# A graph network's attention passes on one core: the one-hot columns renewed group by group, the rows weighed one group behind

## The chip, the cores and the metric

The kernel runs on one core of one Trainium2 chip. The metric is the device time of one execution in microseconds (us), given as the median of several runs. Engines are named as the profile names them: PE is TensorE, PEld its weight loads, DVE VectorE, ACT ScalarE, POOL GpSimd, SP SyncE; a q behind a name (ACTq, SPq, POOLq) is that engine's sequencer, where DMAs are issued.

## The reference, cut to what matters

Four graph layers run one after the other over 3125 nodes and 103125 edges, sorted by destination. The last of them holds two attention convolutions (`g1`, `g2`), and the change is in these:

```
def gat_conv(x, src, dst, edge_attr, W, att_src, att_dst, W_edge, att_edge, bias):
    h = (x @ W).reshape(n, HEADS, C)
    ...
    alpha = jax.nn.leaky_relu(a_src[src] + a_dst[dst] + a_edge, 0.2)
    m = jax.lax.stop_gradient(jax.ops.segment_max(alpha, dst, n))
    alpha = jnp.exp(alpha - m[dst])
    s = jax.ops.segment_sum(alpha, dst, n)
    alpha = alpha / (s[dst] + 1e-16)
    out = jax.ops.segment_sum(alpha[:, :, None] * h[src], dst, n)
    return out.reshape(n, H) + bias
```

What the changed code computes is the last sum: each edge's row of `h` (128 values, four heads of 32) times its weight of each head, added up by destination node.

## The kernel before

Edges are cut into 806 tiles of 128. Nodes are cut into 25 buckets of 128. A tile that reaches into a second bucket is worked twice, so a pass goes over 832 items, taken as 208 groups of four (`GROUP`), 16 items to a turn (`RING`), 52 turns (`TURNS`). Four groups of a turn (`QUADS`) have four places each in the buffers `rows` (the edges' rows) and `hot` (the one-hot columns that say which node of the bucket an edge goes to).

For each of the two attention convolutions these engines work at the same time:

- **POOL** gathers the source rows of every tile from DRAM, one indirect DMA per tile (`gather_tiles`, written by the helper's line 594), in groups of four tiles into four slots of `tile_ring`. The first 296 tiles (`PROB_AT`) come ahead of the gathers of the weights, and 512 behind them. Before it fills a slot again it waits for `tile_out` of the slot. After the last tile it issues 25 gathers `gat<-run_d,nodei`, which bring the segments' sums (`seg_rows`).
- **SP** writes each gathered group out to DRAM, to `rows_d` (`spill`, line 544), as soon as its four tiles have landed.
- **ACT** loads the rows of a group back into `rows` (`load_rows`), with one DMA where the group lies in one bucket (line 1341), and four where it doesn't (line 1350). It waits for the tiles' spill and for PE to be done with the group four back (`item_done`).
- **DVE** makes the one-hot columns of a group (`group_heads`, line 1585: one 128x512 comparison) and weighs the rows of a group (`weigh`, line 1600: one 128x512 product in place, after `load_in`).
- **PE** multiplies columns and rows of a group, eight records of line 786, and adds into PSUM by bucket. It waits for `item_ready`, which `weigh` raises, and raises `item_done`.

The order on DVE is set by `group_step`: in step k it does `heads` for group k and `weigh` for the group that is the lag behind. In the kernel before the lag is two groups, and DVE waits for `item_done` only at even groups, for both groups whose columns it will write over. When the last item is done (`passed`), and `seg_rows` has landed, DVE goes on with line 1976. An execution holds 416 `weigh` and 416 `heads` of the two passes; 208 further instructions of line 1585 belong to another layer's loop, which the change leaves alone.

Of the kernel before, what the change touches and what calls it, by code (L numbers as in the profile page):

```python
# [48 lines left out]
RING = 16  # L49
TURNS = -(-ITEMS // RING)  # L50
ITEMS_RUN = TURNS * RING
# [20 lines left out]
GROUP = 4  # L72
# [29 lines left out]
def gnn_kernel(nc, io, out):  # L102
    with ExitStack() as ctx:
# [5 lines left out]
        def S(name):  # L109

            if name not in sems:
                sems[name] = ctx.enter_context(nc.semaphore(name))
            return sems[name]
# [88 lines left out]
        def cut(a, k):  # L202
            return a.rearrange("p (a b) -> p a b", b=k)
# [89 lines left out]
        HALF = RING // 2  # L293
# [43 lines left out]
        def group_step(i, g, parts, first=False):  # L337

            for part, lag in parts:
                if g >= lag:  # L340
                    part(i, i * QUADS + (g - lag), g - lag)
                elif not first:
                    part(i - 1, i * QUADS + (g - lag), g - lag + QUADS)
# [9 lines left out]
        def hold(eng, sem, val):  # L353


            eng.wait_ge(sem, val)
            eng.sem_inc(S("holds"), 1)
# [1015 lines left out]
        def _(dve):  # L1373
# [9 lines left out]
            def wide(a, k):  # L1383

                return a.unsqueeze(2).to_broadcast([P, a.shape[1], k])
# [170 lines left out]
            def passed(m):  # L1556
                dve.wait_ge(S("item_done"), RING + (m + 1) * ITEMS_RUN)
# [25 lines left out]
            def group_heads(k, g):  # L1583

                return vec.tensor_tensor(cut(hot[:, g * GROUP * P:(g + 1) * GROUP * P], P),  # L1585
                                         iota[:].unsqueeze(1).to_broadcast([P, GROUP, P]),
                                         wide(dloc[:, bass.ds(k * GROUP, GROUP)], P), ALU.is_equal)

            def weighted_pass(n, m):
                def heads(i, k, g):  # L1590
                    if g % 2 == 0:

                        hold(dve, S("item_done"), i * RING + (m * ITEMS_RUN + g * GROUP + HALF))
                    group_heads(k, g)

                def weigh(i, k, g):

                    group = rows[:, g * GROUP * P:(g + 1) * GROUP * P]
                    dve.wait_ge(S(f"load_in{g}"), i * (16 * GROUP) + 16 * GROUP * (n * TURNS + 1))
                    vec.tensor_tensor(cut(group, C), cut(group, C), wide(pT[:, bass.ds(k * (4 * GROUP), 4 * GROUP)], C),  # L1600
                                      ALU.mult).then_inc(S("item_ready"), 1)

                parts = [(heads, 0), (weigh, 2)]
                for g in range(QUADS):
                    group_step(0, g, parts, first=True)
                with dve.Fori(1, TURNS) as i:
                    for g in range(QUADS):
                        group_step(i, g, parts)
                for g in range(2):
                    group_step(TURNS, g, parts[1:])  # L1610
                passed(m)

            def norm(xs, n, ready=None):
# [161 lines left out]
            parts = [(tw_relu, 0), (messages, 2), (add_up, 4), (heads, 0)]  # L1775
# [135 lines left out]
            for g in range(2):  # L1911
# [60 lines left out]
                dve.wait_ge(S("columns_ps"), g + 2)  # L1972
                item_columns(pT, g + 2)
                weighted_pass(1 + g, g)
                dve.wait_ge(S("seg_rows"), 16 * BUCKETS * (g + 1))
                link(vec.tensor_scalar(cnt, has, 1.0, BIG, ALU.subtract, ALU.mult))
# [123 lines left out]
```

## Time and profile before

| | us |
|---|---|
| median of 3 runs | 5241.47 (5235.33 to 5245.68) |
| the profiled execution | 5244.31 |
| its span in the trace | 5242.4 |
| first attention pass, first `weigh` to last product | 3219 to 3889 |
| second attention pass | 4467 to 5138 |

Over the whole span PE is busy 68%, DVE 59%, POOL 54%, ACT 18%. These are averages over stages with different limits: in the attention passes POOL is busy about 77%, and has work all the time. The profile's rows on the passes stand in the section ahead of the prediction, in numbered groups. "issue" in front of an instruction is time in which its engine waited for nothing that the trace shows. Windows are given in microseconds from the span's start.

### The profile page before, as it was taken

How to read it: one execution, taken by the hardware profiler on the slowest of the kernel's cores; microseconds unless marked ns; L12 is line 12 of the kernel's file. 1: busy time of each engine (PE TensorE's matmuls, PEld its weight loads, DVE VectorE, ACT ScalarE, POOL GpSimd, SP SyncE). 2: the span in 40 equal slices, each digit the busy share in tenths (PEclk: the TensorE clock that was granted, in tenths of full speed). 3: DMA queues.
4: the chain of work that ended last, by engine and by line, in shares of the span. 5: the costliest groups of instructions: out<-in, count | busy, mean ns of one | idle time of the engine just before them, and what ended most of it. 6: DMA issues, size and time to landing. Idle time of an engine off the chain costs nothing.

```text
span 5242.4 us, 95241 instructions
## 1 busy us (share of the span) xinstructions
PE 3539.8 (68%) x22615; PEld 2676.4 (51%) x22616; DVE 3088.3 (59%) x7043; ACT 963.8 (18%) x1878; POOL 2815.6 (54%) x2858
## 2 busy tenths in 40 slices
PE   0666699999799999999675623666445650666645
PEld 0555444555577777777355513555435540555534
DVE  4999701211488888888449975444336996444424
ACT  0344400100244444444012200000002210000001
POOL 2000132000477777777037777777754777777771
PEclk9998999999799999999776655666556665666656
DMA  2200021000222222222114555666532564666651
GB/s 58 28 0 0 8 54 56 1 1 1 91 73 73 74 75 74 75 76 73 56 40 92 108 140 170 190 190 192 165 95 49 108 139 133 185 189 190 188 154 33
DMA packets 560305, 484.59 MB, mean 92 GB/s; under 512 B 190977, under 2 KB 467337, under 8 KB 557756
## 3 DMA queue, kind: packets, MB, share of 16 engines
q0 software_dynamic: 85264, 172.48, 13.7%
q1 hardware_dynamic: 396012, 172.96, 12.5%
q10 hardware_dynamic: 78912, 137.73, 8.5%
q8 instruction: 55, 0.90, 0.1%
q14 instruction: 62, 0.51, 0.0%
HBM read 337.28 MB, written 145.62 MB: 92 GB/s over the span
## 4 chain that ended last, share of the span: by engine, by line
POOL 42%; PE 24%; issue 18%; DVE 6%; DMA 2%; ACT 1%; SPq 1%; DVEq 1%; POOLq 0%; ACTq 0%; PEldq 0%
POOL mem L594 29%; POOL rings L594 12%; PE ps L826 9%; PE ps L816 3%; PE ps L703 2%; DVE rings L1513 1%; PE ps L990 1%; PE ps L732 1%; PE ps L738 1%; DVE mem L1511 1%; PE ps L726 1%; POOL gat L594 1%; DMA mem<-tab,srcI 1%; POOL seg_d L682 1%; PE ps L973 1%
## 5 line engine op out<-in xcount | busy, mean ns | idle before, releaser
L594 POOL DMA_INDIRECT mem<-tab,srcI x1616 | 1662.9, 1029 | 492.5 <-issue 487.6
L786 PE MATMUL ps<-rings 128*128 128x128 f32 x3328 | 787.6, 408 | 550.1 <-DVE rings L1600 476.2
L594 POOL DMA_INDIRECT rings<-tab,srcI x832 | 854.4, 1027 | 302.9 <-issue 249.9
L786 PEld LDWEIGHTS ps<-rings 128*128 128x128 f32 x3328 | 670.7, 298 | 667.1 <-issue 666.9
L1585 DVE TENSOR_TENSOR rings<-iota,dloc 128x512 f32<-128x512 f32 x624 | 428.7, 688 | 643.8 <-PE ps L786 636.1
L826 PE MATMUL ps<-mem 128*128 128x512 fp8e4 (+1 forms) x2450 | 482.5, 360 | 23.4 <-ACT mem L1203 14.5
L816 PE MATMUL ps<-rings,mem 128*128 128x128 bf16 x4160 | 313.9, 235 | 161.3 <-DVE rings L1513 122.2
L990 PE MATMUL ps<-mem,rings 128*128 128x256 f32 x1664 | 415.7, 393 | 2.5 <-DVE mem L1736 2.5
L1600 DVE TENSOR_TENSOR rings<-rings,mem 128x512 f32<-128x512 f32 x416 | 286.8, 690 | 164.0 <-DMA rings<-rows_d 163.6
L816 PEld LDWEIGHTS ps<-rings,mem 128*128 128x128 bf16 x4160 | 265.1, 105 | 210.2 <-DVE rings L1513 190.0
L826 PEld LDWEIGHTS ps<-mem 128*128 128x128 bf16 x2450 | 226.8, 99 | 274.5 <-issue 18.1
L616 POOL CAST mem<-mem 128x208 bf16<-128x208 f32 (+2 forms) x54 | 22.8, 423 | 640.0 <-issue 489.5
L1511 DVE TENSOR_SCALAR mem<-mem 128x640 bf16<-128x640 f16 x832 | 314.6, 378 | 24.7 <-PE ps L816 23.7
L990 PEld LDWEIGHTS ps<-mem,rings 128*128 128x128 f32 x1664 | 303.5, 192 | 37.8 <-issue 2.9
L1080 PE MATMUL ps<-mem 128*128 128x100 bf16 x3276 | 266.1, 272 | 64.5 <-DVE mem L1867 64.5
L1080 PEld LDWEIGHTS ps<-mem 128*128 128x128 bf16 x3276 | 252.1, 137 | 81.5 <-issue 63.2
L1026 PEld LDWEIGHTS ps<-attw,mem 128*128 128x128 f32 x1664 | 218.4, 193 | 119.4 <-issue 119.3
L1361 ACT ACTIVATE gat<-gat 128x100 f32<-128x100 f32 x2 | 0.6, 286 | 1445.9 <-DVE gat L1980 1445.9
L1513 DVE TENSOR_SCALAR rings<-mem,dloc 128x128 bf16<-128x128 f16 x832 | 254.2, 306 | 0.0
L1068 PE MATMUL ps<-mem 128*128 128x128 bf16 x1092 | 109.5, 275 | 197.3 <-DVE mem L1853 197.3
L973 PE MATMUL ps<-weights,mem 100*128 100x128 f32 x1664 | 242.2, 289 | 0.0
L594 POOL DMA_INDIRECT mem<-in_ea_rows,item_i x7 | 6.7, 951 | 437.8 <-DVEq L1669 436.0
(327 smaller groups left out, 5315.7 us busy)
## 6 DMA issues: line engine op xcount, KB each, us to landing
rows_d<-mem SPq DMA_DIRECT2D x404, 256.0 KB
rings<-rows_d ACTq DMA_DIRECT2D x376, 256.0 KB
mem<-tab,srcI POOLq DMA_INDIRECT x1616
mem<-ea_d SPq DMA_DIRECT2D x188, 90.0 KB
rings<-tab,srcI POOLq DMA_INDIRECT x832
rings<-rows_d ACTq DMA_DIRECT2D x160, 64.0 KB
run_d<-mem ACTq DMA_DIRECT2D x3, 3224.0 KB, 11.6
mem<-seg_d ACTq DMA_DIRECT2D x2, 3224.0 KB, 13.0
```

The lines of the kernel that those rows point to most:

```text
L594: pool.indirect_dma_start(dst, None, table, bass.IndirectOffsetOnAxis(index, 0)).then_inc(S(sem), 16)
L786: return pe.matmul(ps[:, bass.ds(place, P)], hot[:, u * P:(u + 1) * P], rows[:, u * P:(u + 1) * P], start=False, stop=False, skip_group_ch ...
L816: last = pe.matmul(packed_sum[:, k * P:(k + 1) * P], src_hot[:, c * CW + k * P:c * CW + (k + 1) * P], dst_hot[:, c * P:(c + 1) * P], start ...
L826: pe.matmul(ps[:, a:b], parts16[part][:, k * P:(k + 1) * P], counts[:, k, a:b], start=(part == 0 and k == 0), stop=False, skip_group_check ...
L973: last = pe.matmul(ps[:, 512 + j * P:512 + (j + 1) * P], hid_ring[:, ((g % 2) * GROUP + j) * P:((g % 2) * GROUP + j + 1) * P], w["wfc2"][0 ...
L990: last = pe.matmul(ps[:, o:o + 256], hot[:, u * P:(u + 1) * P], msg_ring[:, m:m + 256], start=(j == 0 or not together), stop=(j == GROUP - ...
L1026: last = pe.matmul(tw1_ps[:, j * 8:(j + 1) * 8], tw_th[:, a:a + P], attw[:], start=True, stop=True, skip_group_check=True)
L1080: last = pe.matmul(z_candidates(j, j + 1), zhotT[:, (s * ZR + j) * P:(s * ZR + j + 1) * P], ztab[:, part * 100:(part + 1) * 100], start=(p ...
L1511: vec.tensor_scalar(src_hot[:, c * CW:(c + 1) * CW], node_iota16, src_col[:, bass.ds(i * RING + u, 1)], None, ALU.is_equal)
L1513: vec.tensor_scalar(dst_hot[:, c * P:(c + 1) * P], node_iota16[:, 0:P], dloc[:, bass.ds(i * RING + u, 1)], src_weight[:, bass.ds(i * RING ...
L1585: return vec.tensor_tensor(cut(hot[:, g * GROUP * P:(g + 1) * GROUP * P], P), iota[:].unsqueeze(1).to_broadcast([P, GROUP, P]), wide(dloc[ ...
L1600: vec.tensor_tensor(cut(group, C), cut(group, C), wide(pT[:, bass.ds(k * (4 * GROUP), 4 * GROUP)], C), ALU.mult).then_inc(S("item_ready"), 1)
```

## The change

The wait for `item_done` is made before every group instead of before every second one, and is for the group's own four places only (the group four back is done). The rows are weighed one group behind the columns instead of two, so the loop's end has one `weigh` left over instead of two. `load_rows` on ACT, the gathers, the spills and the code of PE are the same.

```diff
             def weighted_pass(n, m):
                 def heads(i, k, g):
-                    if g % 2 == 0:
-
-                        hold(dve, S("item_done"), i * RING + (m * ITEMS_RUN + g * GROUP + HALF))
+
+                    hold(dve, S("item_done"), i * RING + (m * ITEMS_RUN + g * GROUP + GROUP))
                     group_heads(k, g)
...
-                parts = [(heads, 0), (weigh, 2)]
+                parts = [(heads, 0), (weigh, 1)]
...
-                for g in range(2):
-                    group_step(TURNS, g, parts[1:])
+                group_step(TURNS, 0, parts[1:])
                 passed(m)
```

DVE's loop over the turns of the first pass, the steps of the third and fourth group and what follows the loop, as it was (L1585 are the columns, L1600 the weighing, L1976 the work behind the pass):

```order
L1585 ISA [waits item_done]
L1585 TENSOR_TENSOR rings<-iota,dloc 128x512
L1599 ISA
L1600 ISA [waits load_in0]
L1600 TENSOR_TENSOR rings<-rings,mem 128x512
L1585 ISA
L1585 TENSOR_TENSOR rings<-iota,dloc 128x512
L1600 ISA [waits load_in1]
L1600 TENSOR_TENSOR rings<-rings,mem 128x512
...
L1600 TENSOR_TENSOR rings<-rings,mem 128x512 [waits load_in2]
L1600 TENSOR_TENSOR rings<-rings,mem 128x512 [waits load_in3]
```

The same place on DVE as it is now (the weighing's line is L1599):

```order
L1585 ISA [waits item_done]
L1585 TENSOR_TENSOR rings<-iota,dloc 128x512
L1599 ISA [waits load_in1]
L1599 TENSOR_TENSOR rings<-rings,mem 128x512
L356 REGISTER_ALU
L1585 ISA [waits item_done]
L1585 TENSOR_TENSOR rings<-iota,dloc 128x512
L1599 ISA [waits load_in2]
L1599 TENSOR_TENSOR rings<-rings,mem 128x512
...
L1599 TENSOR_TENSOR rings<-rings,mem 128x512 [waits load_in3]
```

Third group's columns now come just ahead of the second group's weighing, where the first group's was, and the fourth group's columns have a wait of their own.

## Rows read from the trace of the kernel before

**Rows 1.** Chain that ended last, whole span, shares by engine and by line
```profile
POOL 42%; PE 24%; issue 18%; DVE 6%; DMA 2%; ACT 1%; SPq 1%; DVEq 1%; POOLq 0%; ACTq 0%; PEldq 0%
```

**Rows 2.** The same chain in the window 3219 to 3900, shares by line
```profile
by line: POOL mem L594 70.7%; issue 25.1%; POOL gat L594 3.6%; DMA gat<-run_d,nodei 0.4%; POOLq L672 0.2%; ACT gat L1361 0.0%; DVE gat L1979 0.0%; DVE gat L1980 0.0%; DVE gat L1977 0.0%; DVE gat L1978 0.0%; DVE node L1976 0.0%; DVEq L1975 0
```

**Rows 3.** Timeline, ends of both passes: start us, us, instruction [idle before]
```profile
3887.63 1.15 PE L786 MATMUL ps<-rings 128*128 128x128 f32 x8 [0.17 <-issue]
...
3898.39 0.18 DVE L1976 TENSOR_SCALAR node<-node 128x25 f32<-128x25 f32 x1 [12.61 <-DMA gat<-run_d,nodei]
...
5136.49 1.15 PE L786 MATMUL ps<-rings 128*128 128x128 f32 x8 [0.29 <-issue]
...
5146.06 0.18 DVE L1976 TENSOR_SCALAR node<-node 128x25 f32<-128x25 f32 x1 [11.40 <-DMA gat<-run_d,nodei]
```

**Rows 4.** Gathers of line 594, 3194 to 3864: duration ns min/median/max; then the groups
```profile
L594 POOL DMA_INDIRECT mem<-tab,srcI x512: 940/944/1456, 3194.1 to 3862.8; - x171
...
L594 POOL DMA_INDIRECT mem<-tab,srcI x512 | 513.9, 1004 | 156.1 <-issue 156.1
...
L594 POOL DMA_INDIRECT mem<-tab,srcI x512 | 514.3, 1004 | 156.0 <-issue 156.0
```

**Rows 5.** Windows: us, then PE, PEld, DVE, ACT, POOL busy (instructions), clock, DMA, GB/s
```profile
3219.50:3727.15 507.65, 324.79 (x1389) 276.81 (x1386) 218.23 (x346) 0.00 (x0) 389.97 (x386) 0.62 0.68 189
3727.15:3863.85 136.70, 56.67 (x213) 47.70 (x213) 35.20 (x53) 0.00 (x0) 104.52 (x106) 0.50 0.56 154
4467.80:4935.20 467.40, 297.08 (x1290) 254.00 (x1288) 201.87 (x320) 0.00 (x0) 358.94 (x356) 0.62 0.68 190
4935.20:5112.60 177.40, 83.11 (x316) 69.61 (x317) 52.48 (x80) 0.00 (x0) 136.01 (x136) 0.51 0.58 159
```

**Rows 6.** Timeline, DVE's burst of four and the gather that meets it
```profile
3253.44 0.69 DVE L1585 TENSOR_TENSOR rings<-iota,dloc 128x512 f32<-128x512 f32 x1 [2.92 <-PE ps L786]
3254.05 0.68 DVE L1600 TENSOR_TENSOR rings<-rings,mem 128x512 f32<-128x512 f32 x1
3254.20 1.35 POOL L594 DMA_INDIRECT mem<-tab,srcI  x1 [0.30 <-issue]
...
3254.87 3.78 PE L786 MATMUL ps<-rings 128*128 128x128 f32 x16 [1.69 <-DVE rings L1600]
```

**Rows 7.** Timeline, a burst that meets gathers at its instructions' edges
```profile
3247.93 0.73 DVE L1585 TENSOR_TENSOR rings<-iota,dloc 128x512 f32<-128x512 f32 x1 [5.14 <-PE ps L786]
3248.59 0.68 DVE L1600 TENSOR_TENSOR rings<-rings,mem 128x512 f32<-128x512 f32 x1
...
3247.94 0.95 POOL L594 DMA_INDIRECT mem<-tab,srcI  x1 [0.30 <-issue]
3249.20 0.94 POOL L594 DMA_INDIRECT mem<-tab,srcI  x1 [0.30 <-issue]
```

**Rows 8.** Timeline, later stretch: DVE waits for loads, a pair, and the gather behind it
```profile
3743.52 0.94 POOL L594 DMA_INDIRECT mem<-tab,srcI  x1 [0.30 <-issue]
3743.89 0.69 DVE L1600 TENSOR_TENSOR rings<-rings,mem 128x512 f32<-128x512 f32 x1 [1.49 <-DMA rings<-rows_d]
3744.50 0.68 DVE L1585 TENSOR_TENSOR rings<-iota,dloc 128x512 f32<-128x512 f32 x1
...
3744.76 1.23 POOL L594 DMA_INDIRECT mem<-tab,srcI  x1 [0.30 <-issue]
```

**Rows 9.** Timeline, ACT's issues of loads: two of one DMA, and one group's four
```profile
3265.32 2.37 ACTq L1341 DMA_DIRECT2D rings<-rows_d  x2
...
3706.32 4.04 ACTq L1350 DMA_DIRECT2D rings<-rows_d  x4
```

**Rows 10.** Waits in 3219 to 3895: us in total, times, longest us
```profile
DVE rings L1585 <- PE ps L786: 313.9, 99, 6.0
PE ps L786 <- DVE rings L1600: 237.6, 125, 7.1
...
DVE rings L1600 <- DMA rings<-rows_d: 82.5, 39, 7.0
```

## The prediction

> **What bounds the kernel now.** I read the chain of work first. Over the whole span POOL has 42% of it and another 18% is issue [rows 1]. In the first attention pass the chain holds nothing but POOL's gathers: 70.7% the gathers of the tiles, 25.1% the gap in front of each, 3.6% the 25 gathers behind them [rows 2]. DVE's one-hot columns, its weighing and PE's products don't stand in it. The reader is to see next where the pass ends beside that chain: PE's last product is done at 3887.63 + 1.15 = 3888.78, and DVE goes on at 3898.39, when the last of the 25 gathers has landed. In the second pass that is 5137.64 and 5146.06. So both passes have 9.6 and 8.4 us to spare [rows 3].
>
> Then the pass itself. DVE waits 313.9 us for PE, and PE waits 237.6 us for DVE [rows 10]: DVE works off four instructions in a burst, PE takes two groups in 3.78 us, and neither does anything while the other works [rows 6]. That is what the change takes away. But the pass catches up with the gathers anyway. It starts with 316 tiles gathered (296 and the 20 issued by 3219), or 79 groups, and runs at 507.65 / (346/2) = 2.93 us a group; then, from about 3727, it runs at 136.70 / (53/2) = 5.16 us a group, which is the time of four gathers, and POOL goes on at its own pace in both stretches [rows 5].
>
> **What the change moves.** Step k on DVE becomes wait, columns k, weigh k-1. PE can be given group k-1 while DVE may still make the columns of k+1, since these need only group k-3 done. The alternation of DVE and PE goes. What is late next is ACT's loads: two issues stand 2.37 - 0.34 = 2.03 us apart (0.34 being one issue's own length, so that x2 spans a gap and one issue), and a group of four DMAs takes 4.04 us and about one gap more, 6.1 [rows 9]. With 188 groups of the one and 20 of the other a pass (376 and 160 issues in both passes), that is (188 x 2.03 + 20 x 6.1) / 208 = 2.42 us a group, against 2.93 now. The pass meets the gathers when 2.42 n = 5.25 (n - 79), at n = 147 and 355 us after its start, so near 3575 instead of near 3727. From there each group waits for its gathers as before. The last gather is where it was, so the end is where it was. **What this part is worth: 0 us.** Its cover is the string of gathers. At the end the last group is weighed one step earlier, which gains at most the 0.61 us between two DVE instructions [rows 6], and inside the 9.6 us to spare.
>
> **The added waits.** Each pass has 104 more waits for `item_done`. Behind the waiting instruction stand DVE's columns and the next weighing, and PE waits for that one. The weighing of k-1 stands in front of the wait for k-3, whose products PE began two groups earlier, so the wait is met in the stretch that waits for loads. Cost 0, again inside the same cover. Weighing one group behind also means that DVE wants a load one step sooner; in the early stretch that is part of the 2.42 us a group, in the later stretch the load comes when its tiles are out, in either kernel. ACT, SP, POOL and PE issue what they did, in the same order.
>
> **What touches the path: gathers that wait for DVE.** This is the only term left. A gather takes 0.944 us by the median, but 1.004 us by the mean of 512, in both passes [rows 4]. The surplus is 513.9 - 512 x 0.944 = 30.6 us in the first pass and 31.0 in the second, and it lies on the chain. The rows show whence it comes: the gather at 3254.20 takes 1.35 us, as DVE's instruction of 3254.05 runs till 3254.73; 0.41 us over is the 0.53 us till then, less 0.12. The gather of 3744.76 is met by columns that end at 3745.18: 0.42 less 0.12 is 0.30, and it takes 1.23 - 0.94 = 0.29 over [rows 6, 8]. Where a gather begins at an instruction's edge, as the ones of 3247.94 and 3249.20 do, it pays nothing, and DVE's instruction takes 0.73 for 0.69 [rows 6, 7]. So DVE's two instructions hold a gather off until 0.12 us before their end, and an instruction does so for about 0.52 us of its 0.61.
>
> The Trainium skill says that a DVE instruction with two SBUF inputs contends with a GpSimd instruction that reads SBUF, that whoever issues first has the shared pair for its whole instruction, and that the other fully blocks (SBUF — State Buffer, Who interferes with whom). For the gather the trace agrees (1.35 us). For DVE it doesn't: the weighing of 3248.59 starts inside the gather of 3247.94 and takes its usual 0.68 us [rows 7]. By that rule every DVE instruction would begin in one of the 0.30 us gaps and hold the next gather for some 0.27 us or more, 112 us a pass for 416, where the rows have 30.6.
>
> How much is it per DVE instruction? Before, in the early stretches, (389.97 + 358.94) - (386 + 356) x 0.944 = 48.5 us over 346 + 320 instructions: 0.073 us each. In the later ones (104.52 + 136.01) - (106 + 136) x 0.944 = 12.1 us over 53 + 80: 0.091 us each [rows 5]. The early ones come in bursts of four with starts 0.61 us apart; two of them last 1.21 us, a gather and its gap 1.25, so a gather that was held once finds the edge of an instruction the next time and passes free [rows 7]. The later ones come in ones and twos: a weighing when its load lands, the next columns right behind [rows 8]. After the change all 416 come in such pairs, early too, as DVE then waits for a load ahead of each weighing. **I take 0.091 for all**: 416 x 0.091 = 37.9 us a pass, against 30.6 and 31.0, so +7.3 and +6.9, **+14 us in both**. Bounds: if the early rate stays 0.073, 416 x 0.073 = 30.4, or 0. If pairs meet gathers at random, an instruction finds a gather's start with 0.52/1.31 (1.31 being 1.004 + 0.305 of gap) and holds it 0.26 on average, 0.103 us; that gives 42.9, or +12 a pass, +24 in both. Below nothing: pairs could fall in step with the gathers and hold none; that is the second rival. I take 0.091 as the measured one nearest to the new pattern.
>
> **Sum.** Against the profiled execution: 5244.31 + 14.2 = 5258.5. It lies 2.84 above the median, so I predict a median of 5241.47 + 14.2, about **5255.5 us**, +0.27%.
>
> **Rivals.**
> 1. *No change.* The gathers are held as much as now, the faster early pass is hidden. For it: the count of DVE's instructions is the same, and the chain has no DVE and no PE [rows 2]. Against: the early and late rates differ, 0.073 and 0.091. Time: 5241.5, within 5238 to 5248.
> 2. *Faster: pairs in step with the gathers.* In the later stretch a weighing starts a fixed chain of transfers after its group's last gather, so its place between two gathers is not random. At 3743.89 it starts 0.37 behind a gather, whose place it doesn't disturb, and only its columns hold the next one, 0.29 us [rows 8]. If it starts under 0.08 behind a gather, its pair ends (1.29 - 0.12 = 1.17 behind) before the next one at 1.25, and neither is held. That place is the point from which this decides. With (208 - 147)/208 = 29% of the groups late by the sum above, and 0.091 off for each of their 122 instructions, it takes 11 us a pass off the 37.9, leaving 26.8: -8 in both, 5233.5. If the early pairs fall in step too, it is as low as 5190; no row shows a stretch of that sort.
> 3. *The pass itself becomes the end.* If the loads wanted one step sooner or the added waits make the pass slower than its cover, DVE goes on later than 3898. It has to lose 9.6 us. Only the late stretch can do it, where a group's chain (spill, load, weigh, product) must grow by that much. Nothing for it in rows: 82.5 us of waits for loads in 39 times [rows 10], most of it for tiles not yet there. A faster early pass does crowd the transfers (share 0.68 now [rows 5]), which might make POOL wait for `tile_out`. Price where it happens: 10 to 30 us in both, 5251 to 5271.
> 4. *The change speeds the path*, PE's 237.6 us of waits [rows 10] being worth something. Against it all of [rows 2] and [rows 3]. It would give some hundreds of us. I give it 1 in 100.
>
> **How the numbers follow.** Forecast (gathers held more, +7 to +25): 0.55. Rival 1: 0.30. Rival 2: 0.08. Rival 3: 0.06. Rival 4: 0.01. What a measurement can tell from no change is 0.2%, 10.5 us, so the border is 5252.0. Of the forecast I put 0.12 under it, 0.43 above. Slower: 0.43 + 0.05 of rival 3 = 0.48. Same: 0.12 + 0.27 of rival 1 + 0.03 of rival 2 + 0.01 = 0.43. Faster, with the rest of rivals 1, 2 and 4: 0.09. The range is 5237 to 5271: it leaves out rival 4, most of rival 2 and the ends of the others.
>
> **What would show it.** In the profile after: waits of DVE for PE in the pass fall from 313.9 us to under 100, waits for loads rise; the early stretch runs at 2.4 to 2.5 us a group and ends near 3575 if the pass starts at 3219; 512 gathers sum to 521 us instead of 513.9, with the gaps still 156; the pass's last product stays some 8 us ahead of the landing of the 25 gathers. I am wrong if the gathers' sum stays within 2 us of 514, if it falls, if POOL shows waits other than issue, or if DVE's line behind the pass is released by PE.

## The result, and the profile after

The changed kernel takes 5265.24 us by the median of 6 runs (5262.79 to 5279.28), the kernel before 5240.95 us (5235.33 to 5245.68). The ratio is 1.0053, with a 95% interval from 1.0042 to 1.0064: slower by 24.3 us. The forecast was slower by 14.2, to 5255.5, in a range from 5237 to 5271.

The profiled execution is the slowest of the six, 5279.28 us with a span of 5277.4. Below it is used for how the time is made up, and the median for how much time it is.

The chain that ended last, in the window of the first attention pass, by line, to be read beside [rows 2]:

```profile
by line: POOL mem L594 70.7%; issue 25.0%; POOL gat L594 3.5%; DMA gat<-run_d,nodei 0.4%; POOLq L672 0.2%; DVE gat L1975 0.0%; DVE gat L1976 0.0%; DVE gat L1977 0.0%; DVE gat L1978 0.0%; DVE node L1974 0.0%; DVEq L1973 0.0%; POOLq L680 0.0%
```

It is the chain of before. Now the waits of the same window (us in total, times, longest), beside [rows 5] and [rows 10]:

```profile
DVE rings L1599 <- DMA rings<-rows_d: 407.0, 201, 7.8
...
PE ps L786 <- DVE rings L1599: 283.4, 134, 7.1
POOL mem L594 <- issue: 150.6, 494, 0.3
...
DVE rings L1585 <- PE ps L786: 5.5, 11, 1.0
```

DVE's waits for PE are nearly gone, 313.9 us before and 5.5 now. In their place DVE waits for the loads, 82.5 us before and 407.0 now. POOL still waits for nothing but issue. Where the time came from is in the gathers themselves, 512 in each pass (busy us, mean ns, gap in front), beside [rows 4]:

```profile
L594 POOL DMA_INDIRECT mem<-tab,srcI x512 | 529.2, 1034 | 156.0 <-issue 156.0
...
L594 POOL DMA_INDIRECT mem<-tab,srcI x512 | 529.8, 1035 | 156.1 <-issue 156.1
```

They sum to 15.3 and 15.5 us more than the 513.9 and 514.3 of before, 30.8 us in both, with the gaps unchanged. The rest of the 35.0 us between the two spans, 4.2, lies outside these gathers. Windows of the two stretches of each pass, early and late, columns as in [rows 5]:

```profile
3222.60:3600.70 378.10, 229.85 (x1175) 194.34 (x1173) 190.18 (x291) 0.00 (x0) 293.96 (x277) 0.73 0.70 196
3600.70:3883.86 283.16, 114.51 (x432) 95.89 (x432) 70.78 (x110) 0.00 (x0) 217.24 (x217) 0.51 0.55 152
4485.50:4884.60 399.10, 240.28 (x1208) 204.50 (x1205) 194.78 (x300) 0.00 (x0) 310.09 (x293) 0.71 0.69 193
4884.60:5146.80 262.20, 107.97 (x406) 90.42 (x407) 66.26 (x102) 0.00 (x0) 201.16 (x201) 0.51 0.56 152
```

The early stretch runs at 378.10 / (291/2) = 2.60 and 399.10 / (300/2) = 2.66 us a group, 2.93 before. It meets the gathers at 3600.7, where it was about 3727. Taking 0.944 off each gather, the early stretches hold (293.96 + 310.09) - (277 + 293) x 0.944 = 66.0 us over 591 DVE instructions, 0.112 each, and the late ones (217.24 + 201.16) - (217 + 201) x 0.944 = 23.8 us over 212, again 0.112. Before it was 0.073 and 0.091, as the prediction worked out.

How that looks, in the early stretch of the changed kernel (DVE's rows first, then POOL's of the same window):

```profile
3380.97 0.69 DVE L1599 TENSOR_TENSOR rings<-rings,mem 128x512 f32<-128x512 f32 x1 [2.25 <-DMA rings<-rows_d]
3381.58 0.68 DVE L1585 TENSOR_TENSOR rings<-iota,dloc 128x512 f32<-128x512 f32 x1
...
3382.66 0.69 DVE L1599 TENSOR_TENSOR rings<-rings,mem 128x512 f32<-128x512 f32 x1 [0.40 <-DMA rings<-rows_d]
3383.27 0.68 DVE L1585 TENSOR_TENSOR rings<-iota,dloc 128x512 f32<-128x512 f32 x1
...
3381.75 1.33 POOL L594 DMA_INDIRECT mem<-tab,srcI  x1 [0.30 <-issue]
...
3383.39 1.39 POOL L594 DMA_INDIRECT mem<-tab,srcI  x1 [0.31 <-issue]
```

A weighing waits for its load, the next columns follow at once, and then DVE waits again. In these rows each such pair holds one gather: the one of 3381.75 until 0.12 us before the columns' end at 3382.26 (0.39 over), the one of 3383.39 in the same way (0.44 over).

The whole trace says the same. Of the 1024 gathers of the changed kernel's two passes, 607 begin while neither of DVE's two instructions runs, and none of them takes more than 0.02 us over 0.944. The other 417 begin inside one of the two and have all that is over: 39.0 us those inside weighings, 53.6 those inside columns. 325 of them were held by more than 0.03 us, and for each of these "until 0.12 us before the instruction's end" gives the time within 0.02 us. The kernel before has the same picture: 615 gathers that begin in neither have nothing over, and 196 were held.

The ends of both passes, beside [rows 3]:

```profile
3906.99 1.15 PE L786 MATMUL ps<-rings 128*128 128x128 f32 x8 [1.06 <-DVE rings L1599]
3918.62 0.18 DVE L1974 TENSOR_SCALAR node<-node 128x25 f32<-128x25 f32 x1 [11.78 <-DMA gat<-run_d,nodei]
...
5168.32 1.15 PE L786 MATMUL ps<-rings 128*128 128x128 f32 x8 [0.54 <-DVE rings L1599]
5182.03 0.18 DVE L1974 TENSOR_SCALAR node<-node 128x25 f32<-128x25 f32 x1 [13.85 <-DMA gat<-run_d,nodei]
```

The last product is done 10.5 and 12.6 us before DVE goes on, which it does when the last gather has landed. So the pass's own work did not become the end.

### The profile page after: what moved, and what is told of

It reads as the page before. It is cut to its first block, busy times and chain, and to the rows that moved or that the text cites. A ratio compares the mean times of both kernels' runs of the same rounds, so it can differ in the third digit from the quotient of the medians.

```text
span 5277.4 us, 95653 instructions
## 1 busy us (share of the span) xinstructions
PE 3475.6 (66%) x22615; PEld 2617.8 (50%) x22616; DVE 3103.1 (59%) x7043; ACT 963.9 (18%) x1878; POOL 2835.9 (54%) x2858
## 4 chain that ended last, share of the span: by engine, by line
PE 36%; POOL 31%; issue 15%; DVE 7%; DMA 2%; SPq 2%; DVEq 1%; ACT 1%; POOLq 0%; ACTq 0%; PEldq 0%
POOL mem L594 29%; PE ps L826 9%; PE ps L990 6%; PE ps L816 3%; PE ps L973 3%; PE ps L1026 3%; PE ps L1015 3%; PE ps L703 2%; DVE rings L1513 1%; PE ps L732 1%; PE ps L738 1%; SPq L485 1%; DVE mem L1511 1%; PE ps L1008 1%; PE ps L726 1%
## 5 line engine op out<-in xcount | busy, mean ns | idle before, releaser
L594 POOL DMA_INDIRECT mem<-tab,srcI x1616 | 1683.2, 1042 | 492.6 <-issue 488.6
L786 PE MATMUL ps<-rings 128*128 128x128 f32 x3328 | 716.9, 379 | 649.6 <-DVE rings L1599 568.0
L786 PEld LDWEIGHTS ps<-rings 128*128 128x128 f32 x3328 | 606.2, 271 | 760.3 <-issue 759.4
L1599 DVE TENSOR_TENSOR rings<-rings,mem 128x512 f32<-128x512 f32 x416 | 288.8, 694 | 814.0 <-DMA rings<-rows_d 813.6
L1585 DVE TENSOR_TENSOR rings<-iota,dloc 128x512 f32<-128x512 f32 x624 | 428.4, 687 | 12.4 <-PE ps L786 10.7
L1268 ACT ACTIVATE mem<-ps,mem 128x64 f32<-128x64 f32 x832 | 192.7, 314 | 245.0 <-PE ps L973 203.7
```

Source lines behind the costliest of these rows:

```text
L594: pool.indirect_dma_start(dst, None, table, bass.IndirectOffsetOnAxis(index, 0)).then_inc(S(sem), 16)
L786: return pe.matmul(ps[:, bass.ds(place, P)], hot[:, u * P:(u + 1) * P], rows[:, u * P:(u + 1) * P], start=False, stop=False, skip_group_ch ...
```

## The experiments

Theory A, the prediction's: the path is the string of gathers, a gather that begins while DVE reads two operands from SBUF is held until shortly before that instruction's end, and the change makes more such meetings. Theory B: it is the weighing one group behind, which wants its loads sooner. Theory C: the faster early stretch crowds the transfers, and the gathers take longer for that. Theory D: any DVE instruction disturbs the gathers, whatever it reads.

The first four kernels ran on one chip beside the kernel before, which took 5251.07 us there (median of 29 runs). The last four ran on one chip where it took 5241.98 (10 runs). Times are compared inside each group, by the ratio to the kernel before. The changed kernel itself was run in the second group only.

**The waits alone** (label waits_only). The columns wait before every group, the rows are still weighed two behind.

```diff
-                    if g % 2 == 0:
-
-                        hold(dve, S("item_done"), i * RING + (m * ITEMS_RUN + g * GROUP + HALF))
+                    hold(dve, S("item_done"), i * RING + (m * ITEMS_RUN + g * GROUP + GROUP))
```

> The wait before every group, rows still weighed two groups behind. Theory A (a gather that begins while DVE reads two operands from SBUF is held until 0.12 us before that instruction's end, and what counts is how DVE's instructions are strung: 0.073 us each in bursts of four, 0.11 in pairs): with a wait ahead of every columns instruction the bursts of four go and pairs take their place, 512 gathers sum to about 529 us a pass instead of 514, time 5258 to 5268. Theory B (the cause is the weighing one group behind, which asks for each load one step sooner): gathers sum to 514 us, time 5238 to 5246. Theory C (the faster early pass crowds the transfers, whoever makes it faster): between the two, with the early stretch under 2.8 us a group.

Measured: 5275.15 us, ratio 1.0044 (1.0027 to 1.0061). The gathers of the two passes:

```profile
L594 POOL DMA_INDIRECT mem<-tab,srcI x512 | 526.1, 1028 | 156.1 <-issue 156.1
...
L594 POOL DMA_INDIRECT mem<-tab,srcI x512 | 529.5, 1034 | 156.1 <-issue 156.1
```

The waits alone do nearly all that the whole change does. B, which asks for 514 us, falls. A's 529 is met within 3 us. The time is above its 5258 to 5268, as the kernel before was slower on this chip too; by the ratio it is +23 us. C is left standing here, as this kernel's early stretch is faster too: 385 us for 295 instructions, 2.61 us a group.

**The lag alone** (label lag_only). The changed kernel with the old wait.

```diff
-                    hold(dve, S("item_done"), i * RING + (m * ITEMS_RUN + g * GROUP + GROUP))
+                    if g % 2 == 0:
+
+                        hold(dve, S("item_done"), i * RING + (m * ITEMS_RUN + g * GROUP + HALF))
```

> Rows weighed one group behind, the wait still before every second group and for both. Theory A: DVE now meets a wait for a load ahead of each weighing, so its instructions come in pairs in the stretches that wait for loads; 512 gathers sum to 520 to 530 us a pass, time 5252 to 5268. Theory B: as the changed kernel, 5262 to 5267. If bursts of four survive, 514 us and 5238 to 5246, which speaks for A and against B.

Measured: 5263.31 us, ratio 1.0024 (1.0015 to 1.0034).

```profile
L594 POOL DMA_INDIRECT mem<-tab,srcI x512 | 517.9, 1012 | 156.1 <-issue 156.1
...
L594 POOL DMA_INDIRECT mem<-tab,srcI x512 | 524.6, 1025 | 156.1 <-issue 156.1
```

About half of the loss. One sum lies in A's 520 to 530, the other 2 us under it. Its early stretch is as fast as the changed kernel's (383 us for 291 instructions, 2.63 us a group), so the pace alone doesn't set how long gathers are held, which speaks against C. Either half of the change takes most of DVE's waits for PE away (79.2 us are left with the waits alone and 60.0 with the lag alone, of 313.9), and each breaks DVE's bursts of four, this one less often.

**One more DVE instruction a group, two operands in SBUF** (label more_two_sbuf), and **the same with one operand in PSUM** (label more_one_sbuf). Both are the changed kernel with a second comparison behind the columns, written where nothing reads it. The diff is that of the first; the second takes the numbers 0 to 127 from a copy in PSUM, `side[:, 0:P]`, where the first has `iota[:]`. Both make that copy once a pass.

```diff
             def weighted_pass(n, m):
+                link(vec.tensor_copy(side[:, 0:P], iota[:]))
                 def heads(i, k, g):
...
                     group_heads(k, g)
+                    vec.tensor_tensor(cut(big[:, SLOT + g * GROUP * P:SLOT + (g + 1) * GROUP * P], P),
+                                      iota[:].unsqueeze(1).to_broadcast([P, GROUP, P]),
+                                      wide(dloc[:, bass.ds(k * GROUP, GROUP)], P), ALU.is_equal)
```

> The changed kernel with one more DVE instruction a group, the same comparison as the columns (both operands in SBUF), written to a place that nothing reads. Theory A: 208 more instructions a pass hold gathers for 0.11 us each, 23 us a pass, so 512 gathers sum to about 552 us and the time is 5305 to 5320. Theory C (transfers): nothing is transferred more, 5262 to 5270. Theory D (DVE being busy, whatever it reads): the same as the next run.

> As the run with one more comparison a group, but that comparison takes its first operand from PSUM, so that only one operand comes from SBUF; it is as long and as frequent. Theory A (two SBUF operands hold the gather, one doesn't): the time of the changed kernel, 5260 to 5270, 512 gathers at about 529 us a pass. Theory D (any DVE instruction holds a gather): 5305 to 5320 as the other.

Measured: 5260.85 us, ratio 1.0016 (1.0007 to 1.0026), and 5264.75 us, ratio 1.0024 (1.0013 to 1.0034). The first expectation failed by some 50 us: with half as many instructions again, 624 a pass instead of 416, no more gathers' time was lost. By the ratios both even lose less than the changed kernel, 9.8 and 13.7 us against its 24.3. Two of its passes, then two of the other's:

```profile
L594 POOL DMA_INDIRECT mem<-tab,srcI x512 | 519.9, 1015 | 156.0 <-issue 156.0
...
L594 POOL DMA_INDIRECT mem<-tab,srcI x512 | 528.3, 1032 | 156.0 <-issue 156.0
```

```profile
L594 POOL DMA_INDIRECT mem<-tab,srcI x512 | 524.4, 1024 | 156.0 <-issue 156.0
...
L594 POOL DMA_INDIRECT mem<-tab,srcI x512 | 524.0, 1023 | 156.1 <-issue 156.1
```

So A's price per instruction is wrong. And as the two kernels take nearly the same time, these times exclude neither C nor D. The timelines do exclude D. The added comparison, L1596, with two operands in SBUF, and a gather that begins in it:

```profile
3279.53 0.68 DVE L1596 TENSOR_TENSOR mem<-iota,dloc 128x512 f32<-128x512 f32 x1
3279.77 1.26 POOL L594 DMA_INDIRECT mem<-tab,srcI  x1 [0.30 <-issue]
```

And with one in PSUM, at much the same place:

```profile
3304.89 0.68 DVE L1596 TENSOR_TENSOR mem<-ps,dloc 128x512 f32<-128x512 f32 x1
3305.15 0.94 POOL L594 DMA_INDIRECT mem<-tab,srcI  x1 [0.30 <-issue]
```

The instruction is as long, and the gather isn't held. It is so throughout: 190 gathers begin inside the comparison that reads PSUM, and none of them is held. D falls here. 203 begin inside the one with both operands in SBUF, of which 37 are held, for 6.4 us in all, so even this one costs far less than the 0.11 us for each of 416 that was expected.

For the price, the unit that fits is the unbroken string of DVE's instructions. Counted in the traces of both passes, with a string ending where DVE is idle for 0.1 us or more, and the held time as the gathers' sums less 1024 x 0.944 = 966.7:

| kernel | strings | held, us | us per string | us per instruction |
|---|---|---|---|---|
| before | 272 | 61.5 | 0.23 | 0.07 |
| changed | 418 | 92.3 | 0.22 | 0.11 |
| the waits alone | 430 | 88.9 | 0.21 | 0.11 |
| the lag alone | 381 | 75.8 | 0.20 | 0.09 |
| one more, both in SBUF | 353 | 81.5 | 0.23 | 0.07 |

A string of one instruction costs about 0.1 us (0.09 before, 0.11 changed), one of two 0.19 and 0.24, one of four 0.29 in the kernel before. Its 147 strings of four held 127 gathers, in 124 of the strings; 304 of the changed kernel's 365 pairs held one, and none held two. The windows of the kernel with one more comparison, early stretches:

```profile
3235.00:3625.00 390.00, 238.16 (x1193) 201.79 (x1192) 282.54 (x446) 0.00 (x0) 300.98 (x293) 0.72 0.73 199
4490.00:4910.00 420.00, 253.07 (x1231) 213.00 (x1229) 295.52 (x464) 0.00 (x0) 325.52 (x311) 0.70 0.71 192
```

(300.98 + 325.52) - (293 + 311) x 0.944 = 56.3 us over 446 + 464 instructions are 0.062 each, against 0.112 in the changed kernel. The reason for the unit is the one in [rows 7]: two instructions last 1.21 us and a gather with its gap 1.25, so a gather that was held begins the next one at an instruction's edge, and it passes. The change broke the long strings up, 272 into 418, mostly fours into pairs, and that is its cost. The added instruction made most pairs into threes and joined others into longer strings, and cost nothing. What is open is the rest of the smaller loss: in both kernels with one more comparison the gathers' sums are 6 to 11 us under those of the changed kernel, the ratios give 10 to 15 us, and the profiled execution of each is its slowest of twelve.

**The operands moved to PSUM.** If the second operand in SBUF is the cause, taking it away must give the time back, at the changed kernel's own pace. The changed kernel was run again beside it (label after_again).

> The changed kernel again, beside the next three on one chip. Theory A, as the earlier runs leave it: each unbroken string of DVE's two-operand instructions holds about one gather, for 0.22 us, whatever its length up to four. So: some 210 strings and 46 us of held gathers a pass, 20 to 30 us over the kernel before.

Measured: 5265.58 us, ratio 1.0043 (1.0028 to 1.0058), +23.6. Its gathers sum to

```profile
L594 POOL DMA_INDIRECT mem<-tab,srcI x512 | 528.5, 1032 | 156.1 <-issue 156.1
...
L594 POOL DMA_INDIRECT mem<-tab,srcI x512 | 526.3, 1028 | 156.1 <-issue 156.1
```

which is 26.6 us over before, in an execution whose span is 21.5 us longer: the gathers cover the loss.

First the columns alone (label iota_psum).

```diff
+                link(vec.tensor_copy(side[:, 0:P], iota[:]))
+
+                def pass_heads(k, g):
+                    vec.tensor_tensor(cut(hot[:, g * GROUP * P:(g + 1) * GROUP * P], P),
+                                      side[:, 0:P].unsqueeze(1).to_broadcast([P, GROUP, P]),
+                                      wide(dloc[:, bass.ds(k * GROUP, GROUP)], P), ALU.is_equal)
...
-                    group_heads(k, g)
+                    pass_heads(k, g)
```

> The changed kernel, the columns' comparison taking its numbers 0 to 127 from a copy in PSUM instead of SBUF. Theory A: only the 208 weighings a pass can hold a gather, each alone, for 0.52/1.25 x 0.265 = 0.11 us on average, 23 us a pass instead of 46, so 40 to 50 us below the changed kernel. Theory C (crowded transfers): same time as the changed kernel, as transfers and pace are the same. Theory D (any DVE instruction): same.

Measured: 5216.15 us, ratio 0.9957 (0.9941 to 0.9974), 49.4 us below the changed kernel.

```profile
L594 POOL DMA_INDIRECT mem<-tab,srcI x512 | 497.1, 971 | 156.1 <-issue 156.1
...
L594 POOL DMA_INDIRECT mem<-tab,srcI x512 | 499.1, 975 | 156.1 <-issue 156.1
```

Held time is (497.1 + 499.1) - 1024 x 0.944 = 29.5 us in both passes. The time is as A expected, the rate is not: 0.07 for each of the 416 weighings, where 0.11 was expected for meetings at random. 264 gathers begin inside the columns, which now read PSUM, and none is held; 105 of 156 that begin inside weighings are. At random some 0.52/1.25 of the 416 weighings, 173, would hold one. So where a weighing falls between two gathers is not random; why is open.

Then both (label both_psum): the 16 weights of each partition for a group are copied into `side` behind the columns, and the weighing reads them there.

```diff
+                    at = 2 * P + g * 4 * GROUP
+                    vec.tensor_copy(side[:, at:at + 4 * GROUP],
+                                    pT[:, bass.ds(k * (4 * GROUP), 4 * GROUP)]).then_inc(S("weights_near"), 1)
...
-                    vec.tensor_tensor(cut(group, C), cut(group, C), wide(pT[:, bass.ds(k * (4 * GROUP), 4 * GROUP)], C),
-                                      ALU.mult).then_inc(S("item_ready"), 1)
+                    at = 2 * P + g * 4 * GROUP
+                    dve.wait_ge(S("weights_near"), i * QUADS + (m * TURNS * QUADS + g + 1))
+                    vec.tensor_tensor(cut(group, C), cut(group, C), wide(side[:, at:at + 4 * GROUP], C),
+                                      ALU.mult).then_inc(S("item_ready"), 1)
```

> The changed kernel with neither instruction reading two operands from SBUF: the comparison as in the run before this one, and the weights of a group copied to PSUM by one small DVE copy (128x16) ahead of the weighing. Theory A: no gather is held, 512 gathers sum to 483 us a pass, 85 to 95 us below the changed kernel, 55 to 65 below the kernel before. Theories C and D: no gain, or slower by the copies.

Measured: 5179.64 us, ratio 0.9881 (0.9857 to 0.9905), 85.9 us below the changed kernel. One pass's gathers, the other's is the same; then a stretch of its timeline:

```profile
L594 POOL DMA_INDIRECT mem<-tab,srcI x512 | 484.2, 946 | 156.1 <-issue 156.1
```

```profile
3305.05 0.69 DVE L1611 TENSOR_TENSOR rings<-rings,ps 128x512 f32<-128x512 f32 x1 [1.72 <-DMA rings<-rows_d]
3305.65 0.95 POOL L594 DMA_INDIRECT mem<-tab,srcI  x1 [0.30 <-issue]
3305.65 0.68 DVE L1593 TENSOR_TENSOR rings<-ps,dloc 128x512 f32<-128x512 f32 x1
3306.26 0.17 DVE L1602 COPY ps<-mem 128x16 f32 x1
3306.90 0.95 POOL L594 DMA_INDIRECT mem<-tab,srcI  x1 [0.30 <-issue]
```

The pairs are there as before (weighing, then columns), and the mean gather is 0.946 us. Its early stretch:

```profile
3210.00:3600.00 390.00, 240.87 (x1201) 204.61 (x1200) 206.30 (x450) 0.00 (x0) 294.84 (x313) 0.72 0.73 205
```

With the small copies a group has three instructions on DVE, so that is 390.00 / (450/3) = 2.60 us a group, at 205 GB/s. C falls: the transfers are the same, they come as fast as in the changed kernel (2.60 and 2.66 us a group, 196 and 193 GB/s), and no gather is held.

Last, the same two edits on the kernel before (label before_both_psum), with its bursts of four and its waits for PE.

> The kernel before with the same two operands moved to PSUM. Theory A: its 30.6 and 31.0 us of held gathers go, 512 gathers sum to 483 us a pass, 55 to 65 us below the kernel before, and as fast as the other with both in PSUM, since the order of DVE's instructions then costs nothing: the early stretch at 2.93 us a group meets the gathers at group 191 of 208, still in time. If the pass's own pace then sets the end, it is slower than the other by up to 10 us.

Measured: 5177.50 us, ratio 0.9873 (0.9854 to 0.9893), 64.5 us below the kernel before. Its gathers sum to 484.2 us a pass too. With the holding gone, the two orders of DVE's work differ by 2.1 us, inside either one's spread (5171.70 to 5186.12, and 5175.44 to 5180.61). Both are faster than either kernel of the change.

## Why the prediction was right, and where it was not

- **What bounds the pass** was right. The chain is POOL's gathers, 70.7% in both kernels, and the pass ends 10.5 and 12.6 us ahead of what waits for the last landing. The 308 us of waits for PE that DVE was rid of bought nothing.
- **The pace** was near. The pass was to meet the gathers at group 147; in the time windows it did at (291/2) = 146 and 150. The rate of 2.42 us a group, from ACT's issues alone, was 2.60 and 2.66, above the 2.4 to 2.5 given, and the stretch ended near 3601 instead of 3575. What adds the 0.2 was not looked into; nothing hung on it.
- **The added waits** cost nothing by their own length, DVE waits 5.5 us for PE in the window. The prediction put them at 0 for that, and looked for the split of DVE's bursts only in its last term, as an effect of the waits for loads. The run with the waits alone shows that they split the bursts too, and do nearly all of the loss.
- **The term on the path** had the right mechanism and sign, and the wrong size. The step that failed is "I take 0.091 for all". The 0.091 came from 133 instructions of the late stretches of before, which came in 81 strings, 48 of them a single instruction, and not in the pairs that the change makes. It gave 37.9 us a pass and a gathers' sum of 521; measured were 529.2 and 529.8, so the held time was 529.2 - 483.3 = 45.9 and 46.5, or 0.112 an instruction, early and late. The forecast's +14.2 us was +24.3 by the medians. That this still lies in the range is owed to its upper part, which was priced by the next point and by rival 3, and not to the term itself.
- **Its upper bound** was low too. "If pairs meet gathers at random" divided by 1.31, a gather with the holding already in it, and took 0.26 us for the mean. A gather not yet held comes every 1.25 us, and is held for 0.265 on average: 0.53/1.25 x 0.265 = 0.112, which is the mean that was measured. The agreement is in part luck, as the meetings are not random: by the trace it is 39.0/416 = 0.094 for the weighings and 53.6/416 = 0.129 for the columns, and weighings whose columns hold nothing have 0.07.
- **The unit** was wrong: holding was priced per instruction. The run with 208 more two-operand instructions a pass lost nothing more, against the 47 us that this pricing asks. Counted by strings, the change makes 418 out of 272, at 0.23 us each before and 0.22 after, so the rate could have been read from the kernel before; the number of strings would have had to be foreseen.
- **Rivals.** No change at all, 0.30, is excluded by the interval. The rival of pairs in step with the gathers was not seen: late pairs cost 0.112 an instruction, as the early ones. The pass as the end did not come, nor a faster path.
- **The rule of the Trainium skill** (SBUF — State Buffer, Who interferes with whom), that a DVE instruction with two SBUF inputs contends with a GpSimd instruction that reads SBUF and one with a single such input, outside its two-port modes, doesn't, is borne out: 484.2 us a pass against 528.5 and 526.3 of the changed kernel beside it. That the one that issues first blocks the other until it is finished (the same page, Summary: rules for kernel authors) holds nearly to the end where DVE is first, and not where the gather is: 489 of DVE's instructions of the changed kernel began 0.1 to 0.9 us inside a gather, and none took over 0.69 us.

## What to carry to other kernels

When an engine in the background is freed, ask what it shares with the engine on the path: here nothing on the path waited for VectorE, and the order and grouping of its instructions alone moved the time by 24 us. Where GpSimd's gathers are the path, give VectorE's instructions one operand from PSUM, if there is room: 64 to 86 us here for 768 bytes a partition. To price such holding, count unbroken strings of instructions and compare their spacing with the gathers' own period, rather than adding instructions. The 0.22 us a string is of this spacing (0.61 us) and this period (1.25 us), and no run here has others.

## What the runs showed that was not expected

- Holding doesn't add up. 624 two-operand instructions a pass held gathers for (519.9 + 528.3) - 966.7 = 81.5 us in both passes, 416 for 88.1 (in the execution of the second run of the changed kernel) to 92.3.
- A 128x512 f32 comparison or product with one operand in PSUM takes 0.68 to 0.69 us, as with both in SBUF, so the move is free on VectorE but for the small copy of 0.17 us.
- A gather is held till 0.12 us before the instruction's end, while the instruction that it meets at its edge is lengthened by only 0.04 us [rows 7].
